# Four engine order tables of a two-layer transformer kernel, written anew

## The diff under test

The four tables in `ORDERS` (PE, DVE, ACT, POOL) list the same steps in another order; SP has no table. Nothing else differs. The diff, cut to the parts that the text speaks of:

```diff
 ORDERS = dict(
     pe=[
-        ("kq", 2), ("scores", 1, 0), ("scores", 1, 1), ("scores", 1, 2), ("z", 0), ("project_v",),
-        ("transpose3",), ("v", 2), ("scores", 1, 3), ("route",), ("kq", 3), ("scores", 2, 0), ("rank",),
-        ("scores", 2, 1), ("scores", 2, 2), ("z", 1), ("v", 3), ("scores", 2, 3), ("kq", 4), ("transpose2",),
...
-        ("scores1", 4), ("scores1", 5), ("scores", 3, 1), ("scores1", 6), ("row_max", 11), ("row_max", 12),
-        ("scores1", 7), ("scores", 3, 2), ("row_max", 13), ("z", 2), ("row_max", 14), ("row_max", 15),
-        ("row_max", 16), ("v", 4), ("scores", 3, 3), ("kq", 5), ("row_max", 17), ("row_max", 18), ("row_max",
...
+        1), ("kq", 2), ("project_v",), ("scores", 1, 0), ("scores", 1, 1), ("z", 0), ("scores", 1, 2),
+        ("scores", 1, 3), ("v", 2), ("transpose3",), ("kq", 3), ("scores", 2, 0), ("route",), ("scores", 2,
+        1), ("scores", 2, 2), ("rank",), ("z", 1), ("scores", 2, 3), ("v", 3), ("kq", 4), ("transpose2",),
...
+        ("scores", 3, 1), ("scores1", 5), ("row_max", 10), ("row_max", 11), ("scores1", 6), ("row_max", 12),
+        ("row_max", 13), ("scores1", 7), ("z", 2), ("scores", 3, 2), ("scores", 3, 3), ("row_max", 14), ("v",
+        4), ("row_max", 15), ("kq", 5), ("row_max", 16), ("row_max", 17), ("row_max", 18), ("scores", 4, 0),
...
-        41), ("row_max", 42), ("z", 6), ("scores", 7, 3), ("row_max", 43), ("mix1", 1), ("project1",),
-        ("shift_rows",), ("z", 7), ("sort",), ("exps", 0), ("exps", 1), ("ao",), ("gate", 0), ("value", 0),
-        ("exps", 2), ("exps", 3), ("transpose1",), ("transpose_xq",), ("gate", 1), ("value", 1), ("turn", 0),
+        41), ("row_max", 42), ("scores", 7, 3), ("mix1", 1), ("z", 6), ("row_max", 43), ("sort",), ("z", 7),
+        ("project1",), ("shift_rows",), ("ao",), ("gate", 0), ("exps", 0), ("exps", 1), ("value", 0), ("exps",
+        2), ("gate", 1), ("exps", 3), ("exps", 4), ("transpose_xq",), ("value", 1), ("turn", 0), ("exps", 5),
...
     dve=[
-        ("scores", 1, 0), ("scores", 1, 1), ("norm", 0), ("ln3_root",), ("scores", 1, 2), ("ln3_apply",),
-        ("ln2_stats",), ("scores", 1, 3), ("route",), ("scores", 2, 0), ("scores", 2, 1), ("norm", 1),
-        ("scores", 2, 2), ("place",), ("ln2_root",), ("scores", 2, 3), ("ln2_apply",), ("row_max", 0),
...
-        ("row_max", 10), ("scores", 3, 1), ("norm", 2), ("row_max", 11), ("row_max", 12), ("block_max1", 1),
-        ("running_max1",), ("scores", 3, 2), ("row_max", 13), ("row_max", 14), ("row_max", 15), ("row_max",
-        16), ("shift1", 3), ("sum1", 0), ("sum1", 1), ("scores", 3, 3), ("sum1", 2), ("sum1", 3), ("row_max",
-        43), ("mix1", 1), ("norm", 7), ("project1",), ("shift_rows",), ("ln0_stats",), ("ln0_root",),
-        ("round_x", 0), ("round_x", 1), ("round_x", 2), ("ln0_apply",), ("ln1_apply",), ("add_ao",), ("gate",
-        0), ("value", 0), ("gate", 1), ("value", 1), ("gate", 2), ("conv",), ("up1", 0), ("project", 0, 0),
+        ("ln3_stats",), ("scores", 1, 0), ("scores", 1, 1), ("ln3_root",), ("ln3_apply",), ("scores", 1, 2),
+        ("scores", 1, 3), ("ln2_stats",), ("scores", 2, 0), ("norm", 1), ("route",), ("scores", 2, 1),
+        ("scores", 2, 2), ("place",), ("ln2_root",), ("ln2_apply",), ("scores", 2, 3), ("row_max", 0),
...
+        ("block_max1", 0), ("row_max", 10), ("row_max", 11), ("row_max", 12), ("row_max", 13), ("scores", 3,
+        1), ("block_max1", 1), ("running_max1",), ("scores", 3, 2), ("shift1", 3), ("sum1", 0), ("sum1", 1),
+        ("sum1", 2), ("sum1", 3), ("scores", 3, 3), ("row_max", 14), ("row_max", 15), ("row_max", 16),
+        7, 1), ("row_max", 40), ("norm", 6), ("scores", 7, 2), ("row_max", 41), ("scores", 7, 3), ("mix1", 1),
+        ("project1",), ("round_x", 0), ("row_max", 42), ("norm", 7), ("row_max", 43), ("round_x", 1),
+        ("round_x", 2), ("shift_rows",), ("ln0_stats",), ("ln0_root",), ("ln0_apply",), ("add_ao",), ("gate",
+        0), ("ln1_apply",), ("value", 0), ("conv",), ("gate", 1), ("value", 1), ("up1", 0), ("gate", 2),
+        ("up1", 3), ("round_h", 3, 0), ("round_h", 3, 1), ("round_h", 3, 2), ("down1",), ("split", 1),
     ],
     act=[
...
-        ("scores1", 5), ("scores1", 6), ("scores1", 7), ("scores", 3, 0), ("scores", 3, 1), ("scores", 3, 2),
-        ("shift1", 0), ("z", 2), ("shift1", 1), ("shift1", 2), ("v", 4), ("shift1", 3), ("scores", 3, 3),
...
+        ("scores1", 5), ("scores1", 6), ("scores", 3, 0), ("scores1", 7), ("scores", 3, 1), ("shift1", 0),
+        ("shift1", 1), ("z", 2), ("shift1", 2), ("shift1", 3), ("scores", 3, 2), ("scores", 3, 3), ("kq", 5),
...
     pool=[
-        ("norm", 0), ("norm", 1), ("spread_queries1",), ("norm", 2), ("scatter",), ("shift1", 0), ("shift1",
+        ("norm", 0), ("norm", 1), ("spread_queries1",), ("scatter",), ("norm", 2), ("shift1", 0), ("shift1",
         1), ("shift1", 2), ("shift1", 3), ("totals1", 1, 4), ("totals1", 4, 8), ("norm", 3), ("blend1", 7, 4),
...
     ],
```

More of the change, by code:

```diff
@@ L142 @@
     pe=[
-        ("kq", 0), ("divide", 0), ("v", 0), ("divide", 1), ("kq", 1), ("divide", 2), ("scores", 0, 0), ("v",
-        1), ("scores", 0, 1), ("divide", 3), ("scores", 0, 2), ("join",), ("scores", 0, 3), ("project_y",),
-        ("kq", 2), ("scores", 1, 0), ("scores", 1, 1), ("scores", 1, 2), ("z", 0), ("project_v",),
-        ("transpose3",), ("v", 2), ("scores", 1, 3), ("route",), ("kq", 3), ("scores", 2, 0), ("rank",),
-        ("scores", 2, 1), ("scores", 2, 2), ("z", 1), ("v", 3), ("scores", 2, 3), ("kq", 4), ("transpose2",),
@@ L148 @@
-        ("keys1",), ("row_max", 0), ("row_max", 1), ("queries1",), ("values1",), ("scores", 3, 0), ("row_max",
-        2), ("scores1", 0), ("row_max", 3), ("row_max", 4), ("scores1", 1), ("row_max", 5), ("row_max", 6),
-        ("scores1", 2), ("row_max", 7), ("row_max", 8), ("scores1", 3), ("row_max", 9), ("row_max", 10),
-        ("scores1", 4), ("scores1", 5), ("scores", 3, 1), ("scores1", 6), ("row_max", 11), ("row_max", 12),
-        ("scores1", 7), ("scores", 3, 2), ("row_max", 13), ("z", 2), ("row_max", 14), ("row_max", 15),
@@ L153 @@
-        ("row_max", 16), ("v", 4), ("scores", 3, 3), ("kq", 5), ("row_max", 17), ("row_max", 18), ("row_max",
[L154 to L161, removed]
-        ("row_max", 38), ("row_max", 39), ("scores", 7, 1), ("row_max", 40), ("scores", 7, 2), ("row_max",
@@ L163 @@
-        41), ("row_max", 42), ("z", 6), ("scores", 7, 3), ("row_max", 43), ("mix1", 1), ("project1",),
-        ("shift_rows",), ("z", 7), ("sort",), ("exps", 0), ("exps", 1), ("ao",), ("gate", 0), ("value", 0),
-        ("exps", 2), ("exps", 3), ("transpose1",), ("transpose_xq",), ("gate", 1), ("value", 1), ("turn", 0),
-        ("exps", 4), ("attend", 0, 0), ("exps", 5), ("exps", 6), ("gate1", 0), ("down", 0), ("gate", 2),
-        ("exps", 7), ("exps", 8), ("value", 2), ("turn", 1), ("exps", 9), ("attend", 0, 1), ("exps", 10),
@@ L168 @@
[L168 to L177, removed]
@@ L178 @@
-        ("exps", 36), ("exps", 37), ("exps", 38), ("turn_x",), ("transpose_hq", 2), ("attend", 3, 0), ("exps",
-        39), ("exps", 40), ("transpose_hq", 3), ("exps", 41), ("attend", 3, 1), ("exps", 42), ("exps", 43),
-        ("down1",), ("attend", 3, 2), ("attend", 3, 3),
+        ("kq", 0), ("divide", 0), ("kq", 1), ("divide", 1), ("v", 0), ("divide", 2), ("scores", 0, 0),
+        ("scores", 0, 1), ("divide", 3), ("scores", 0, 2), ("join",), ("scores", 0, 3), ("project_y",), ("v",
+        1), ("kq", 2), ("project_v",), ("scores", 1, 0), ("scores", 1, 1), ("z", 0), ("scores", 1, 2),
@@ new lines @@
+        ("scores", 1, 3), ("v", 2), ("transpose3",), ("kq", 3), ("scores", 2, 0), ("route",), ("scores", 2,
+        1), ("scores", 2, 2), ("rank",), ("z", 1), ("scores", 2, 3), ("v", 3), ("kq", 4), ("transpose2",),
+        ("keys1",), ("row_max", 0), ("queries1",), ("row_max", 1), ("row_max", 2), ("values1",), ("row_max",
+        3), ("scores", 3, 0), ("scores1", 0), ("row_max", 4), ("row_max", 5), ("scores1", 1), ("row_max", 6),
+        ("row_max", 7), ("scores1", 2), ("scores1", 3), ("row_max", 8), ("row_max", 9), ("scores1", 4),
@@ new lines @@
+        ("scores", 3, 1), ("scores1", 5), ("row_max", 10), ("row_max", 11), ("scores1", 6), ("row_max", 12),
+        ("row_max", 13), ("scores1", 7), ("z", 2), ("scores", 3, 2), ("scores", 3, 3), ("row_max", 14), ("v",
+        4), ("row_max", 15), ("kq", 5), ("row_max", 16), ("row_max", 17), ("row_max", 18), ("scores", 4, 0),
+        ("row_max", 19), ("scores", 4, 1), ("row_max", 20), ("row_max", 21), ("scores", 4, 2), ("z", 3),
+        ("row_max", 22), ("row_max", 23), ("scores", 4, 3), ("row_max", 24), ("row_max", 25), ("kq", 6), ("v",
@@ new lines @@
+        5), ("row_max", 26), ("row_max", 27), ("scores", 5, 0), ("row_max", 28), ("probs_T1", 0, 0),
+        ("scores", 5, 1), ("probs_T1", 0, 1), ("row_max", 29), ("row_max", 30), ("z", 4), ("scores", 5, 2),
```

(101 more changed lines are left out.)

## The computation

```python
x = L0_attn_x                                # (16, 512, 128) float32
xn = _layernorm(x)
x = x + _L0_attn_ref(xn, ...) + _L0_ffn_ref(xn, ...)
xn = _layernorm(x)
return x + _L1_attn_ref(xn, ...) + _L1_ffn_ref(xn, ...)

# _L0_attn: 16 heads of 64, causal softmax attention
#     scores = einsum(k, q); softmax(masked scores / 8); z = einsum(v, attn); out = W_O z
# _L0_ffn: layernorm, causal conv over 3 rows, attention with 16 heads of 8 and rope, then
#     layernorm and a router: one of 4 experts per row, silu(gate) * value, projection
# _L1_attn: 16 heads of 8 over 8 blocks of 64 keys: running maximum and sum per block,
#     o = o + (ob - o) * (l / l_new)
# _L1_ffn: blockwise FP4 rounding of x, silu(gate) * up, FP4 rounding of h, down
```

## Where the time went without the edit

| | before |
|---|---|
| median of 3 runs (lowest to highest) | 3572.19 us (3565.97 to 3573.68) |
| span of the profiled execution | 3561.9 us |
| PE busy | 3055.1 us (86%) |
| PEld busy (weight loads, beside PE) | 1694.9 us (48%) |
| DVE busy | 2179.6 us (61%) |
| ACT busy | 1777.2 us (50%) |
| POOL busy | 858.2 us (24%) |
| mean granted PE clock | 0.942 |
| chain that ended last, by engine | PE 67%, DVE 16%, ACT 6%, POOL 4%, issue 3%, DMA 2% |

### Profiler output for the unedited kernel

The page is one execution under the profiler, slowest core; times in us unless marked ns, Lnnn a source line. Parts: engine busy times, 40 slices in busy tenths (PEclk is TensorE's granted clock), DMA queues, the critical chain, the costliest instruction groups (busy, mean ns, idle before and its releaser), DMA issues.

```text
span 3561.9 us, 53255 instructions
## 1 busy us (share of the span) xinstructions
PE 3055.1 (86%) x19535; PEld 1694.9 (48%) x19535; DVE 2179.6 (61%) x4810; ACT 1777.2 (50%) x4252; POOL 858.2 (24%) x1140
## 2 busy tenths in 40 slices
PE   2689799898989989898988989898898989898764
PEld 1245455454545545454554545454554645454432
DVE  5554665756666675667667666766667576654442
ACT  0255555465545546555555655555554555555421
POOL 0010222313222131322223132312213231221323
PEclk7699999999999999999999999999999999999965
DMA  4130302021020302002030300103030120200000
GB/s 105 20 45 1 53 2 44 13 31 26 8 49 2 45 13 37 19 11 46 2 46 11 42 15 18 39 2 55 2 44 12 21 36 2 52 2 12 9 12 3
DMA packets 112900, 89.39 MB, mean 25 GB/s; under 512 B 11202, under 2 KB 107268, under 8 KB 112644
## 3 DMA queue, kind: packets, MB, share of 16 engines
q1 hardware_dynamic: 93956, 70.25, 12.6%
q0 software_dynamic: 4096, 8.40, 0.9%
q10 hardware_dynamic: 14592, 7.34, 0.7%
HBM read 27.05 MB, written 16.19 MB: 12 GB/s over the span
## 4 chain that ended last, share of the span: by engine, by line
PE 67%; DVE 16%; ACT 6%; POOL 4%; issue 3%; DMA 2%; SPq 2%; ACTq 0%; POOLq 0%; DVEq 0%
PE ps L1584 8%; PE ps L1601 7%; PE ps L1742 5%; PE ps L1721 4%; PE ps L1822 4%; DVE nma L1210 4%; PE ps L1561 3%; PE ps L1656 3%; PE ps L1574 3%; PE ps L1645 3%; PE ps L1632 3%; PE ps L1623 3%; PE ps L1702 3%; PE ps L1587 2%; DVE dm L1396 2%
## 5 line engine op out<-in xcount | busy, mean ns | idle before, releaser
L877 ACT ACTIVATE share_a<-ps,nma 128x128 f32<-128x128 f32 (+3 forms) x1024 | 530.7, 525 | 493.8 <-DVE nma L1210 457.8
L1210 DVE TENSOR_REDUCE nma<-ps 128x2 f32<-128x256 f32 (+3 forms) x512 | 420.3, 824 | 376.1 <-PE ps L1587 374.0
L945 ACT ACTIVATE share_z<-ps 128x512 f32<-128x512 f32 (+1 forms) x704 | 372.4, 559 | 355.6 <-PE ps L1723 223.0
L1275 DVE TENSOR_REDUCE nmx<-ps 128x1 f32<-128x384 f32 (+3 forms) x704 | 426.6, 634 | 182.5 <-PE ps L1704 180.6
L722 POOL TENSOR_TENSOR vn<-va,rla 128x512 f32<-128x512 f32 x128 | 133.5, 1043 | 1395.9 <-DVE rla L1181 1395.9
L1702 PE MATMUL ps<-kst,qst 96*128 96x128 bf16 (+3 forms) x1024 | 275.3, 319 | 116.0 <-DVE nmx L1275 77.5
L1601 PE MATMUL ps<-share_a,vn 128*64 128x512 f32 (+3 forms) x2048 | 318.2, 454 | 23.5 <-POOL vn L722 22.4
L1721 PE MATMUL ps<-qst,kst 99*128 99x512 bf16 (+3 forms) x1024 | 257.7, 305 | 41.7 <-DMA qst<-share_h 23.7
L798 POOL TENSOR_TENSOR share_s<-share_s 128x352 f32<-128x352 f32 (+1 forms) x80 | 80.4, 1006 | 830.1 <-DVE share_s L1084 830.1
L1584 PE MATMUL ps<-kq_odd 64*128 64x128 f32 (+3 forms) x1024 | 215.2, 497 | 50.0 <-ACT share_a L877 48.1
L1561 PE MATMUL ps<-xnTd,wkqT 128*128 128x512 f32 x512 | 251.0, 613 | 0.0
(11 more groups left out here) (250 smaller groups left out, 5812.2 us busy)
## 6 DMA issues: line engine op xcount, KB each, us to landing
qst<-part SPq DMA_DIRECT2D x144, 128.0 KB
kst<-part SPq DMA_DIRECT2D x144, 128.0 KB
share_r<-h_sorted SPq DMA_DIRECT2D x16, 448.0 KB, 3.5
y_sorted<-share_a ACTq DMA_DIRECT2D x16, 448.0 KB, 3.0
xin<-in_L_attn_x SPq DMA_DIRECT2D x16, 256.0 KB, 3.9
...
```

The costliest lines, as they stand in the source:

```text
L877: activation(pa[:, h % 4, OFF[t]:OFF[t] + P * (t + 1)], ps[:, b + k, 0:P * (t + 1)], ACT.Exp, bias=nma[:, h, t:t + 1], accum_out=la[:, h, ...
L945: activation(pt[:, n % 2, h % 4:h % 4 + k, 0:wd], src, ACT.Exp, scale=SCALE_B)\
L1210: v.tensor_reduce(nma[:, 2 * p:2 * p + 2, t], ps[:, b:b + 2, 0:P * (t + 1)], AX.X, ALU.max, negate=True).then_inc(amax, 1)
L1275: v.tensor_reduce(nmx[:, h:h + k, t], src, AX.X, ALU.max, negate=True).then_inc(bmax_ready, 1)
```

## Timing with the edit

| | before | after |
|---|---|---|
| median | 3572.93 us (3565.97 to 3579.13, 4 runs) | 3425.42 us (3414.25 to 3431.37, 4 runs) |
| span of the profiled execution | 3561.9 us | 3429.6 us |
| PE busy | 3055.1 us | 3007.2 us |
| DVE busy | 2179.6 us | 2128.0 us |
| mean granted PE clock | 0.942 | 0.929 |

The account below looks back on a forecast made before the run. PE was taken to bound each pass; about 4 us gained less 1.75 us lost gave 2.25 us per pass, over some 14 full passes 30 us, from 3572 to 3542 us. The range was 3500 to 3592 us.

Parts of the forecast that it names:

- PE bounds a pass, and only its idle stretches can move: Whole pass: no step, wait or buffer changes, so time moves only through PE's idle stretches; 2.25 us net gain per pass.
- The head gains about 2.5 us: First attention up to transpose2: useful work fills PE's waits and a normalisation moves forward, together about 2.5 us gained per pass.
- the three waits: First attention: PE's waits of 1.17 us (scores 1 2), 0.83 us (z 1) and 0.69 us (v 3, z 1's eviction) are addressed.
- the earlier normalisation ahead of transpose2: Ahead of transpose2: the normalisation moves forward, counted within the roughly 2.5 us gain, without a size of its own.
- The softmax loses 1.5 to 2 us: Second layer's softmax: the new order gets worse, an estimated loss of 1.5 to 2 us per pass.
- the new waits: Second layer's softmax: row_max 14 to 16 and scores 3 3 behind POOL's block and four sums; kq 5 behind ACT's four exponentials.
- Later pairs and ao gain 1.5 us: Later pairs: v away from z saves about 1 us; ao ahead of exps 0 about 0.5 us net.
- The move of v away from z: Later pairs: the same move as in the first attention should save about 1 us more.
- The way to the slower side: Softmax holds PE 4 us longer, DVE's waits delay experts 2 us: 3600 us; chance of over 0.2% slower 0.27.

## Looking back

### Why the time fell by 147 us and not by 30

**The main cause.** No single move made the gain: PE waits less in most parts of a pass of the loop, which shrank from 205.76 to 197.72 us. With each step counted in the part where the old tables have it, the head (from the first product of the first attention to the second layer's values) gave 2.62 of the 8.04 us, the softmax of the second layer with the steps behind it 1.32, the later pairs of heads up to the projection ao 2.31, and the experts 1.79. 4.84 us are gaps between PE's steps (19.69 to 14.85 us per pass): those ahead of row_max, scores, project1 and exps fell from 12.70 to 0.96 us, while those ahead of v, z, kq and transpose2 rose from 3.94 to 10.83. That each part counts is shown by putting it back alone into the new tables: the head cost 50 us, the softmax 30, the later pairs 113, the tail with the experts 85. These do not add up to 147, since an old part next to a new one makes waits at the seam (z 7 waited 3.70 us behind the old pairs, 2.23 behind the new). Between the first and the last of 16 starts of kq 0 the trace is 114.8 us shorter; what lies before the first and behind the last gives 4.5 and 13.0 us, together 132.3 us of span.

**PE bounds a pass, and only its idle stretches can move.** Right in direction, too narrow in size: of the 8.04 us, 3.2 are not gaps. The attend steps, now in pairs, take 0.99 us less of PE's own time, and the scores steps 2.16 us less, while the kq steps, one of them now at half clock, take 1.08 us more. How much of the 2.16 us is the order and how much the granted clock was not separated.

**The head gains about 2.5 us.** The size is right (2.62), but by luck, as the difference of two larger terms. Up to kq 4 it gained 4.43 us, with the three waits gone that the forecast named (for an exponential ahead of scores 1 2, for norm 1 ahead of z 1, and ahead of v 3); then 1.81 us were lost, 1.32 of them to a wait that the prediction did not have. It counted the earlier normalisation ahead of transpose2 as a gain as well, but that normalisation now overtakes the store of the output from the same buffer (16.96 us under way): the step that uses the normalised input waited 0.64 us in every pass before and 1.96 us in the mean after, up to 4.36. With the head alone put back, it waited 0.64 us again.

**The softmax loses 1.5 to 2 us.** This is the step that failed, in sign: the stretch gained 1.32 us, which makes 3.1 of the 5.8 us per pass by which the forecast missed. The prediction took the 4.95 us for which a small DVE operation (dm) stood beside POOL's 7.47 us of subtraction, and PE's wait of 5.48 us behind it, as given, and put the new waits on top. One of these came as forecast: kq 5 waited 2.00 us for ACT. Another, of 4.48 us ahead of v 4, came without having been named. But what they were added to went. The subtractions stayed at 7.48 us, dm fell to 1.27, and PE's wait of 5.48 us was gone; PE's gaps in the stretch fell from 8.12 to 6.83 us. The runs show that the price of dm hung on when POOL arrived: with POOL's scatter (its four indirect DMAs, which sort rows for the experts) moved one step forward in the otherwise old tables, dm stood 0.76 us, that wait of PE became 2.11 us, and the kernel took 3508.7 us, 57 us less. With all of the softmax's steps in the new order in the otherwise old tables it took 3555.1 us, ratio 0.9977 (0.9963 to 0.9990), also with dm at 1.27. So the regrouping of row maxima and sums is indeed dear, as the prediction argued: of the 3.88 us per pass that the one moved step gives to the old tables it leaves 0.99, and none of that in the stretch itself. But it is paid out of an old order that was worse than it had to be. In the new tables the scatter's own place is worth nothing (3422.5 us with it put back), since there POOL waits ahead of the subtractions in either place. Whether the old grouping with the scatter moved would beat the new one inside the new tables was not run.

**Later pairs and ao gain 1.5 us.** Undersized: 2.31 us. The move of v away from z gave 0.5 us instead of 1 (v 5, v 6 and v 7 take 0.89 us each instead of 1.04 to 1.09). The old waits ahead of project1 and exps 0 (1.5 us each) went, and one of 2.3 us ahead of z 7 came.

**The experts.** The prediction had no term for them, as no row of idle time shows what they could gain. They gained 1.79 us: 0.99 from attend steps in pairs, 0.58 from ao, which takes 7.31 us instead of 7.89, and the rest in small amounts.

**The way to the slower side** named a softmax block that holds PE 4 us longer and experts delayed by 2 us, at 3600 us. Neither came. That case lay outside the stated range, which ended at 3592.
